# Moving GpSimd's gate product behind two gathers, the gate sums behind the second up product, and TensorE's register loads ahead of it

**Profile.** One profiled execution on the slowest core, in us unless ns is written; L12 is line 12 of the kernel. 1 busy time (PEld: TensorE's weight loads), 2 busy tenths in 40 slices (PEclk: granted clock), 3 DMA queues, 4 the chain that ended last, 5 costly groups with the idle time before them and its releaser, 6 DMA issues.

```text
span 218.3 us, 7418 instructions
## 1 busy us (share of the span) xinstructions
PE 191.0 (87%) x2517; PEld 166.3 (76%) x2518; DVE 180.1 (82%) x411; ACT 117.2 (54%) x378; POOL 135.5 (62%) x243
## 2 busy tenths in 40 slices
PE   5679998999999999999988675786999999999990
PEld 1568787887887878878867425686999999999970
DVE  6178989999999999999997589774777888776954
ACT  2667677877888767778643332532444444444000
POOL 0363466665688888866312838666777676755833
PEclk9999999999999999999999888899999999999998
DMA  5789992000006700000101200011111112212813
GB/s 163 236 229 382 378 258 74 3 5 3 0 5 181 212 0 3 3 0 5 53 27 50 74 0 0 3 48 36 53 48 48 48 48 48 45 27 72 298 56 96
DMA packets 21871, 18.11 MB, mean 83 GB/s; under 512 B 2313, under 2 KB 18770, under 8 KB 21842
## 3 DMA queue, kind: packets, MB, share of 16 engines
q1 hardware_dynamic: 19010, 13.85, 20.5%
q0 software_dynamic: 1280, 2.62, 5.1%
q10 hardware_dynamic: 1552, 1.25, 1.8%
HBM read 12.86 MB, written 4.85 MB: 81 GB/s over the span
## 4 chain that ended last, share of the span: by engine, by line
PE 55%; DVE 27%; issue 9%; POOL 3%; DMA 2%; ACT 2%; SPq 0%; DVEq 0%; ACTq 0%; POOLq 0%
PE score L867 8%; PE bank L878 8%; PE bank L867 8%; PE bank L647 7%; DVE rsum L1168 6%; PE score L704 5%; DVE smax L1151 5%; PE bank L735 4%; PE bank L742 3%; DVE lo_hot L1369 2%; DMA h<-in_x_columns 2%; PE score L700 2%; DVE s_sb L1158 2%; DVE stats L1191 2%; DVE res L1189 1%
## 5 line engine op out<-in xcount | busy, mean ns | idle before, releaser
L1001 ACT ACTIVATE pt_sb<-bank 128x512 f32<-128x512 f32 x48 | 26.1, 595 | 14.1 <-PE bank L647 14.1
L1151 DVE TENSOR_REDUCE smax<-score 128x16 f32<-128x1024 f32 x24 | 29.0, 1209 | 5.5 <-PE score L704 5.2
L440 POOL TENSOR_TENSOR k<-kt,cst 128x512 f32<-128x512 f32 x24 | 25.1, 1047 | 10.2 <-ACT kt L991 9.8
L1158 DVE TENSOR_TENSOR s_sb<-score,smax 128x1024 f32<-128x1024 f32 x24 | 29.4, 1224 | 0.8
L593 POOL DMA_INDIRECT early<-xm_scratch,tok_i x22 | 23.4, 1062 | 9.6 <-issue 4.9
L1168 DVE RECIPROCAL rsum<-bank 128x128 f32<-128x128 f32 x24 | 22.9, 954 | 3.1 <-PE bank L742 2.8
L647 PE MATMUL bank<-cst,s_sb 128*128 128x128 f32 x192 | 25.4, 275 | 0.0
L704 PE MATMUL score<-k,q 64*128 64x256 f32 x192 | 24.9, 375 | 0.0
L647 PEld LDWEIGHTS bank<-cst,s_sb 128*128 128x128 f32 x192 | 21.2, 140 | 2.4 <-issue 2.3
L878 PE MATMUL bank<-w,pt_sb 128*128 x160 | 22.2, 282 | 0.0
L1014 ACT ACTIVATE vbd<-bank 64x64 f32<-64x64 f32 x96 | 20.7, 216 | 1.8
(11 more groups left out here) (225 smaller groups left out, 416.1 us busy)
## 6 DMA issues: line engine op xcount, KB each, us to landing
w_up<-in_L_ffn_W SPq DMA_DIRECT2D x2, 2048.0 KB, 13.1
w<-in_L_ffn_W SPq DMA_DIRECT2D x8, 256.0 KB, 5.0
y_scratch_a<-zero_row SPq DMA_DIRECT2D x1, 1024.0 KB
y_scratch_b<-zero_row SPq DMA_DIRECT2D x1, 1024.0 KB
xm_scratch<-xm SPq DMA_DIRECT2D x8, 128.0 KB, 2.1
ya<-y_scratch_a SPq DMA_DIRECT2D x4, 256.0 KB, 3.4
early<-in_x SPq DMA_DIRECT2D x1, 512.0 KB, 7.2
early<-in_ctx SPq DMA_DIRECT2D x1, 512.0 KB, 3.4
```

What stands on the lines that cost most here:

```text
L440: g.tensor_tensor(k2[:, n % 3, :, :, :], kt[:, n % 2, :].rearrange("c (b u k) -> c b u k", b=2, u=1).to_broadcast([P, 2, NQ, S]), mask_p.r ...
L1001: A(pt_sb[:, b, :], ps_pt[b][:, :], ACT.Exp, scale=SCALE).then_inc(a_pt, 1)
L1151: v.tensor_reduce(smax[:, :, :], score[:, :, :].rearrange("q b (p k) -> q b p k", k=S), AX.X, ALU.max).then_inc(d_mx, 1)
L1158: v.tensor_tensor(s_sb[:, :, :].rearrange("q b (p k) -> q (b p) k", k=S), score[:, :, :].rearrange("q b (p k) -> q (b p) k", k=S), smax[:, ...
```

**Old kernel.**

- median of 3 runs: 222.08 us (220.94, 222.08, 226.88)
- the profiled execution: its time: 220.72 us
- its span: 218.3 us
- PE busy: 191.0 us (87%)
- DVE busy: 180.1 us (82%)
- POOL busy: 135.5 us (62%)
- ACT busy: 117.2 us (54%)
- mean granted TensorE clock: 0.98

**Computes.**

```python
logits = x @ router_w + router_b                 # 8 experts
topv, topi = jax.lax.top_k(logits, 2)
topw = jax.nn.softmax(topv, axis=-1)
onehot = jax.nn.one_hot(topi, 8)
comb = einsum('bsk,bske->bse', topw, onehot)     # gates
h1 = einsum('bsd,edf->ebsf', x, W1) + b1         # 128 -> 512
h2 = einsum('bsd,edf->ebsf', x, W2) + b2
h = h2 * jax.nn.silu(h1)
eo = einsum('ebsf,efd->ebsd', h, W3) + b3        # 512 -> 128
y = einsum('bse,ebsd->bsd', comb, eo)
```

**Modification.** GpSimd forms hi_g after the gathers of slots 2 and 3, not ahead of all gathers. On TensorE the products with hi_g come behind the second up product, and the three register loads (the experts of the first turn, last, ahead) come ahead of it.

```diff
             four_experts()
-            part = [P, 2 * NT, 3, NG]
-            pool.wait_ge(g_gr, 5)
-            g.tensor_tensor(hi_g[:, :, :, :], hi_hot[...].to_broadcast(part),
-                            gate_p[...].to_broadcast(part), ALU.mult).then_inc(g_gp, 1)
             pool.wait_ge(xm_out, 16 * NT)
             pool.wait_ge(y_zero, 48)
             pool.wait_ge(d_tok, 1)
...
             for i in range(1, 5):
                 gather(i, 0)
                 gather(i, 1)
+                if i == 1:
+                    part = [P, 2 * NT, 3, NG]
+                    pool.wait_ge(g_gr, 5)
+                    g.tensor_tensor(hi_g[:, :, :, :], hi_hot[...].to_broadcast(part),
+                                    gate_p[...].to_broadcast(part), ALU.mult).then_inc(g_gp, 1)
...
             up(0)
             permute(1)
-            gate_products()
+            pe.wait_ge(g_ex, 2)
+            ea, _, _, _ = experts_of(0)
+            pe.wait_ge(d_ex, 1)
+            last = pe.value_load(last_i[0:1, 0:1], ...)
+            ahead = pe.value_load(last_i[0:1, 1:2], ...)
             pe.wait_ge(a_xgt, 2)
             pe.wait_ge(a_w, 2)
             up(1)
+            gate_products()
             pe.wait_ge(d_xs, 1)
             turn_slots()
-            pe.wait_ge(g_ex, 2)
-            ea, _, _, _ = experts_of(0)
             down(0, ea, 0)
-            pe.wait_ge(d_ex, 1)
-            last = pe.value_load(last_i[0:1, 0:1], ...)
-            ahead = pe.value_load(last_i[0:1, 1:2], ...)
             def turn_of(i, more):
```

More of the change, by code:

```diff
@@ L579, in _ @@
             four_experts()
-            part = [P, 2 * NT, 3, NG]
-            pool.wait_ge(g_gr, 5)
-            g.tensor_tensor(hi_g[:, :, :, :], hi_hot[:, :, :].rearrange("q c (u j) -> q c u j", u=1).to_broadcast(part),
-                            gate_p[:, :, :].rearrange("q r (c u) -> q c r u", u=1).to_broadcast(part),
-                            ALU.mult).then_inc(g_gp, 1)
             pool.wait_ge(xm_out, 16 * NT)
@@ L601, in _ @@
                 gather(i, 1)
+                if i == 1:
+                    part = [P, 2 * NT, 3, NG]
+                    pool.wait_ge(g_gr, 5)
+                    g.tensor_tensor(hi_g[:, :, :, :], hi_hot[:, :, :].rearrange("q c (u j) -> q c u j", u=1).to_broadcast(part),
+                                    gate_p[:, :, :].rearrange("q r (c u) -> q c r u", u=1).to_broadcast(part),
+                                    ALU.mult).then_inc(g_gp, 1)
             pool.wait_ge(d_row, 2)
@@ L902, in _ @@
             permute(1)
-            gate_products()
+            pe.wait_ge(g_ex, 2)
+            ea, _, _, _ = experts_of(0)
+            pe.wait_ge(d_ex, 1)
+            last = pe.value_load(last_i[0:1, 0:1], min_val=FEWEST, max_val=NJ // 2 - 1)
+            ahead = pe.value_load(last_i[0:1, 1:2], min_val=FEWEST - 1, max_val=NJ // 2 - 2)
             pe.wait_ge(a_xgt, 2)
@@ L906, in _ @@
             up(1)
+            gate_products()
             pe.wait_ge(d_xs, 1)
             turn_slots()
-            pe.wait_ge(g_ex, 2)
-            ea, _, _, _ = experts_of(0)
             down(0, ea, 0)
-            pe.wait_ge(d_ex, 1)
-            last = pe.value_load(last_i[0:1, 0:1], min_val=FEWEST, max_val=NJ // 2 - 1)
-            ahead = pe.value_load(last_i[0:1, 1:2], min_val=FEWEST - 1, max_val=NJ // 2 - 2)
             def turn_of(i, more):
```

**After the run.** Change in run time: -0.94%.

The kernel after takes 220.09 us (median of 20 runs, 219.16 to 222.02) against 222.56 us of the kernel before (median of 20 runs, 220.42 to 226.88). The ratio is 0.9906, 95% interval 0.9883 to 0.9930, so the change gains 0.9% or 2.1 us (222.56 less 0.9906 of it). The ratio is formed without the executions that are over 1.5% above the fastest of their kernel, so it is a little nearer to 1 than the quotient of the two medians (0.9889). The two profiled executions differ by less: 219.21 against 220.72 us, and a span of 217.2 against 218.3 us.

The account below looks back on a forecast made before the run. TensorE runs without a gap from 149.4 to 200 us, so the expert loop's start, then VectorE and the gathers, decide. The loop starts about 1.1 us earlier: 222.08 - 1.1 is 221.0, likeliest 220.8 us, range 219.0 to 222.3 us.

Parts of the forecast that it names:

- The main cause: Ahead of the loop: GpSimd's product holds VectorE's last lo_hot about 2.1 us; moved, the first up product comes about 1.7 us earlier.
- What held VectorE: At the w_now copy, near 141.7 us: the moved product, at about 141.2 to 143.4 us, may hold it as lo_hot was.
- The hold given back: On VectorE after a held w_now copy: slots, second hidden tile and first output come only about 0.3 us earlier than before.
- TensorE's slack of 0.8 us: At the loop's first turn: xs come near 151.1 us, TensorE took them at 152.34; its slack behind VectorE is used up.
- The register loads: TensorE idles 0.62 and 1.73 us on them; moved ahead, the permutation covers perhaps a third, about 0.5 us net.
- The other comparisons: VectorE's fifteen lo_hot comparisons ahead of the last: they share 3.1 us, 0.21 us each.
- The prediction's sum: Whole kernel: the expert loop runs about 1.1 us earlier, 222.08 - 1.1 is 221.0 us.
- The forecast median of 220.8 us: Whole kernel: 220.8 us likeliest, below the 221.0 us sum because two of four times before lie near 220.8.

**Why the prediction came true, and where its steps missed.**

**The main cause, shown.** GpSimd's gate product, a 2.2 us operation with nobody waiting for it yet, ran at the same moment as the last of VectorE's lo_hot comparisons and held it, so that it took 2.34 us; most of the comparisons before it took 0.24 us. The token sums on TensorE, and with them the first up product, waited for that. With the product behind two gathers the first up product starts 6.46 us after hi_hot instead of 8.24 us, 1.78 us sooner. With the product put back alone it was 8.24 us again, and the gain shrank from 0.9% to 0.2% (ratio 0.9976, 0.9940 to 1.0012, which can't be told from 1). With the order of before and the product cut to one sixteenth (the gates of the other parts left out) it was 6.42 us, and the ratio 0.9863 (0.9818 to 0.9908): at least about what the whole change gave, with nothing moved. Moving the product is not shown to pay alone, though: with it moved and TensorE's register loads in their old places the ratio was 0.9966 (0.9928 to 1.0005). Clear of noise is only the gain of both together, 0.9906 (0.9883 to 0.9930).

**What held VectorE.** The prediction said that GpSimd's product keeps VectorE's operation off until it ends, and that the moved product would do the same to the w_now copy (of an expert's up weights). Both came: the copy took 2.26 us instead of 0.70 us. I then believed that two-input operations would escape, and that was wrong: a multiply-and-maximum that read w_up twice took 2.79 us beside the product, and a comparison times a tile of ones 2.29 us instead of 0.34 us. Operations with only one tensor from SBUF and one from PSUM ran beside it in their usual 1.12 us. The Trainium skill, SBUF — State Buffer, section "Who interferes with whom", states both halves: an instruction of VectorE with two SBUF inputs contends with a GpSimd instruction that reads SBUF, and so do copies and comparisons with a scalar in their two-port modes, while one with a single SBUF input outside these modes does not. The lengths above agree with it.

**The hold given back, too small.** The prediction had VectorE some 1.8 us ahead at first and only 0.3 us ahead after the held copy, and TensorE's slack of 0.8 us behind VectorE used up. The slack was used up: in the trace after, TensorE waits 0.47 us for the xs of the loop's first turn, so VectorE does set the time there. The 0.3 us were too little. Counted from hi_hot the held copy indeed ends only 0.08 us earlier than before, but those xs start 0.79 us earlier (150.69 less 131.21 against 151.24 less 130.97). Before the change VectorE had waited 0.48 us for a gather and 0.16 us for ScalarE right behind its copy:

```profile
145.02 0.29 DVE L1396 TENSOR_SCALAR xs<-early 128x256 f32<-128x256 f32 x1 [0.48 <-DMA early<-xm_scratch,tok_i]
...
145.48 1.13 DVE L1408 SCALAR_TENSOR_TENSOR pt_sb<-bank,w_now,s_sb 128x128 f32<-128x128 f32 x4 [0.16 <-ACT s_sb L1088]
```

After the change the held copy filled that time, and neither wait is left:

```profile
144.63 0.28 DVE L1397 TENSOR_SCALAR xs<-early 128x256 f32<-128x256 f32 x1
144.83 1.12 DVE L1409 SCALAR_TENSOR_TENSOR pt_sb<-bank,w_now,s_sb 128x128 f32<-128x128 f32 x4
```

So the hold cost less than its length. With the product cut to one sixteenth in the new order, the copy was 1.56 us shorter, but VectorE then waited 0.51 us for a gather and 0.71 us for ScalarE, and the stage was only 0.5 us shorter (19.33 against 19.83); the ratio was 0.9865 (0.9832 to 0.9899) against 0.9906 (0.9883 to 0.9930), and these overlap.

**The register loads, wrong.** The prediction counted the permutation as cover for a third of the three loads and a net gain of about 0.5 us. The cover is complete: ahead of the second up product TensorE idles 0.37 us, and what ends it is ScalarE's copy of the slots, not a load. With the loads back in their old places the same wait was 0.37 us too, so the loads added nothing to it: TensorE's sequencer must have read the registers while the permutation still ran. But the gain did not show in the trace: from the first up product to the transposition it takes 13.13 us before and 13.37 us after, since gaps of 0.62 and 1.73 us turned into waits for ScalarE, for VectorE and at the entry of the loop. The timed runs leave it open: with the loads back in their old places and all else as after the kernel took 221.10 us, ratio 0.9966 (0.9928 to 1.0005), some 1.3 us more than the whole change, while with the product cut the old order and the new one gave 0.9863 and 0.9865. Somewhere between 0 and 1.3 us is all that can be said; the profile of the kernel with the loads back was blurred by 1.7 us of half clock over its first up product.

**The other comparisons, wrong.** Fifteen lo_hot in 3.1 us were read as 0.21 us each. They start some 0.16 us apart, and one of them takes 0.97 us: it is held by GpSimd's other wide operation, hi_t, in both kernels. In the trace before:

```profile
134.73 0.97 DVE L1369 TENSOR_SCALAR lo_hot<-iota_bf,part_f 128x128 bf16<-128x128 bf16 x1
134.83 0.82 POOL L576 TENSOR_TENSOR hi_t<-hi_hot,cst 128x384 bf16<-128x384 f32 x1
```

The change leaves this second hold in place.

**The size.** The prediction's sum was 1.1 us. The profiled pair gives 1.1 us by the spans (218.3 and 217.2 us) and 1.5 us by the times (220.72 and 219.21 us) and by the stage (21.37 and 19.83 us); the VectorE lead of 0.79 us in place of 0.3 us accounts for nearly all of that difference. The timed runs give 2.1 us (1.6 to 2.6). The product's cost in the stage is 1.86 us by the traces (21.37 less 19.51 us), and 3.0 us by the runs with it cut to one sixteenth (1.4% of 222.5, interval 2.0 to 4.0), unless the zeros in place of the other gates shorten something too, which wasn't tested. How much of the missing 1 us belongs to the product and how much to the loads stays open.

The executions that were profiled are near the fastest of their kernels (220.72 where the lowest is 220.42, 219.21 where it is 219.16), so they tell little about what the median loses. There is a hint. Of 35 more executions of the kernel before, nine took 220.26 to 220.98 us and all others 221.83 us or more. In the profile of the faster kind the half clock lay over the permutation product, behind which TensorE waited 1.55 us anyway. The kernel with only the product put back was profiled in an execution of the longer kind (222.31 us), and there the half clock lay over the first up product, which the work behind it waits for: 3.42 us instead of 2.02 us. That this is what the median of the kernel before loses is not shown.

The forecast median of 220.8 us lay close to the measured 220.09 us partly by luck: the forecast gain was half of the measured one, and it was taken off the fast end of the times before.

**What to carry to other kernels.**

An operation of GpSimd that nobody waits for is not free when it runs beside VectorE: look in the timeline for a VectorE operation several times its usual length with a GpSimd operation of that length beside it, and place the GpSimd operation where VectorE idles or reads from PSUM. Moving it from one VectorE operation to another pays only as far as the new victim has slack. Here it was 2.34 us against 0.24 at the old place and 2.26 against 0.70 at the new one, and of these 1.56 us some 0.5 us reached the end of the stage. Making the product shorter was worth at least about as much as moving it (ratios 0.9863 and 0.9906, with intervals that overlap).

**What the runs showed of the hardware.**

GpSimd can be the one that is held. In the kernel before, the first permutation table on VectorE (line 1355, two tensors read from SBUF, 1.23 us) and a GpSimd addition over 48 elements of one partition start together, and here GpSimd's is the one that is stretched:

```profile
132.28 1.23 DVE L1355 SCALAR_TENSOR_TENSOR move<-cst,key 128x1024 f32<-128x1024 f32 x1
```

```profile
132.28 1.34 POOL L555 TENSOR_TENSOR ex_f<-ex_f 1x48 f32<-1x48 f32 x1
```

The addition over 96 elements in front of it took 0.38 us.

The time at which TensorE's clock is halved wanders between executions. TensorE idles 3.3 us for the permutation table in most of them, and in the kernels before and after the granted clock is 0.50 from about 134.5 us to 137.8 us. With the product back it was 0.50 from 140 to 143 us, with the loads back from about 135 to 141.9 us, and in the kernel with one sixteenth of the product in the old order it was over by 134 us. The sixteen matrix products of the first up product took 2.02 us before, 2.13 us after, and in these three kernels 3.42, 3.75 and 2.02 us. A profile of a single execution can therefore be off by 1.4 to 1.7 us in this product alone, as much as is at issue here, and so the lengths above are compared from the same starting operation and beside the granted clock.
